# Clearing the expert slots in 13 pieces and loading three modulation matrices one shift later, on the SP queue of an AdaLN attention and MoE kernel

## The chip, the cores and the metric

One NeuronCore of a Trainium2 chip runs the whole kernel as one program. The metric is the device time of one execution in microseconds (us), as the median of several runs.

## The reference

The input is 2 batches of 1024 tokens with 512 features. The layer is modulated attention with a memory term, and then a modulated mixture of experts:

```python
mod = (_silu(L0_c) @ L0_wmod).reshape(L0_c.shape[0], 6, 1, -1)
sa, ca, ga, sb, cb, gb = (mod[:, 0], mod[:, 1], mod[:, 2], mod[:, 3], mod[:, 4], mod[:, 5])
...
h = _layernorm(x, axis=-1) * (1 + ca) + sa
x = x + ga * _L0_attn_ref(h, ...)
h = _layernorm(x, axis=-1) * (1 + cb) + sb
x = x + gb * _L0_ffn_ref(h, ...)
```

The attention has 4 query groups over 8 key heads of width 16. The softmax scores are `scores = einsum('bsqhd,bthd->bqhst', qh, kh) * scale` over all 1024 keys, and their peak has to be subtracted. The expert part sends each token to its best 2 of 8 experts (`jax.lax.top_k(logits, K)`) and adds the weighted expert outputs. `L0_wmod` has six parts of 512 columns; the last three (sb, cb, gb) serve the second layer norm and the expert part only.

## The kernel before, in words

The program has four blocks: `project_and_attend`, `route`, `experts` and `combine`. The change lies in the first, and there on one engine alone: the SP queue, which issues nearly all DMAs of this block in the order in which they are written.

The first stage projects q, k and v in four quarters and stores q and k as a high and a low part in DRAM (`q_parts`, `k_parts`). The second stage, which this case is about, is the attention. It goes over 16 groups `g` (2 batches by 8 key heads, `GROUPS`). A group has 8 steps (`STEPS`): its two halves `c` of 512 queries by four key tiles. A step has four heads `h`. For each head TensorE (PE) does three things in turn: `score` (L889, two products of keys and queries into the arena's score banks, which ScalarE exponentiates at L568), `score_peak` (L823, two products for a group that comes 24 heads later, whose maximum VectorE takes at L687), and `weigh` (L905, eight products of the step before with the values).

The peak is subtracted inside the product: `stack_q` has rows for the negated peaks, the "shift". For half `c` of group `g` PE turns the found peaks round (`turn_shift`, L832), ScalarE copies them out (L529, L530), GpSimd makes the low part (L392), and SP's `load_shift(g, c)` (L310) writes them with four DMAs of 8 KB into `stack_q`. The turn for `(g, 1)` stands in step 2 of group `g`, and that for `(g + 1, 0)` in step 6. The first score of each half (steps 0 and 4) waits for them:

```python
if h == 0 and t == 0:
    pe.wait_ge(shift_loaded, 64 * (2 * g + c + 1))
```

`load_stacks(g)` (L290, L296, L298) loads keys and queries of a group: six DMAs of 32 KB and six of 256 KB, each onto 16 partitions, and for the first three groups two small ones of ones. There are three buffers, so that `load_stacks(g + 2)` is issued when the last score of group `g - 1` is done.

Two other loads stand on the same queue. `wmod_b` takes three parts of `wmod` (3 x 1024 KB); `modulate_rows` (L926) uses them in step 3 of group 1. `slots_x` is the DRAM buffer of 39 tiles of 128 rows into which `route` later scatters tokens; it must be zero before that, and is cleared by a DMA from a row of zeros in SBUF, which GpSimd sets (`zeros_set`). SP's last waits of the block are for `slots_zeroed` and `shift_loaded`.

Of the kernel before, what the change touches and what calls it, by code (L numbers as in the profile page):

```python
# [14 lines left out]
P = 128  # L15
BATCH, SEQ, D = 2, 1024, 512
# [9 lines left out]
SLOT_TILES = 2 * TILES + EXPERTS - 1  # L26
# [139 lines left out]
def project_and_attend(nc, core, m, dram):  # L166
# [35 lines left out]
    wmod_b = core.at(27456, [3, KD, D])  # L202
    sign = core.at(27456, [BATCH, D])
    rows_b = core.at(33600, [D])
    zeros = core.at(34112, [D])
# [12 lines left out]
    def slot_of(p):  # L218
# [24 lines left out]
    wmod_b_loaded, rows_kept, zeros_set, slots_zeroed = (  # L243
        core.sem(n) for n in ("wmod_b_loaded", "rows_kept", "zeros_set", "slots_zeroed"))
# [3 lines left out]
    def part_count(j, n):  # L248
        return 5 * j + min(n, 5)

    def scores_until(s):

        return place["score", s, NQ - 1, 1] + 1

    with nc.Block() as block:
        @block.sync
        def _(sp):
            xs = dram.x.rearrange("(i p) d -> p i d", p=P)
            wm = dram.wmod.rearrange("(k p) (n d) -> n p k d", p=P, n=6)
            sp.dma_start(m.c_cols[:, :], dram.c).then_inc(c_loaded, 16)  # L260
            sp.dma_start(m.mw[:, 0:1], dram.mw.partition_broadcast(P)).then_inc(mw_loaded, 16)
            sp.dma_start(wmod[:, SCALE_A], wm[SCALE_A]).then_inc(wmod_loaded[SCALE_A], 16)
            sp.dma_start(m.x[:, 0:4, :], xs[:, 0:4, :]).then_inc(x_loaded[0], 16)
            sp.dma_start(m.consts[:, :], dram.consts).then_inc(consts_loaded, 16)
            sp.dma_start(wmod[:, SHIFT_A], wm[SHIFT_A]).then_inc(wmod_loaded[SHIFT_A], 16)
            sp.dma_start(wqkv, dram.wqkv.rearrange("(k p) n -> p k n", p=P)).then_inc(wqkv_loaded, 16)
            sp.dma_start(m.x[:, 4:8, :], xs[:, 4:8, :]).then_inc(x_loaded[1], 16)
            sp.dma_start(wmod[:, GATE_A], wm[GATE_A]).then_inc(wmod_loaded[GATE_A], 16)
            sp.dma_start(memn, dram.memn).then_inc(memn_loaded, 16)
            sp.dma_start(m.x[:, 8:16, :], xs[:, 8:16, :]).then_inc(x_loaded[2], 16)  # L270
            sp.dma_start(m.gate[:, :, :], dram.gate.rearrange("(k p) e -> p k e", p=P)).then_inc(m.gate_loaded, 16)

            def store_parts(j, n):
                s = part_count(j, n)
                if n < NQ:
                    to = [dram.q_parts[part, :, j, n, :] for part in (HIGH, LOW)]
                else:
                    to = [dram.k_parts[part, :, j * CHUNK:(j + 1) * CHUNK] for part in (HIGH, LOW)]
                sp.wait_ge(part_high_ready, s + 1)
                sp.dma_start(to[HIGH], part_high[:, s % 2, :].bitcast(F32)).then_inc(part_stored[s % 2], 16)  # L280
                sp.wait_ge(part_low_ready, s + 1)
                sp.dma_start(to[LOW], part_low[:, s % 2, :].bitcast(F32)).then_inc(part_stored[s % 2], 16)

            def load_stacks(g):

                b, h, u = g // NH, g % NH, g % BUFFERS
                for half, row in enumerate(HALVES):
                    keys = slice(b * SEQ + half * CHUNK, b * SEQ + (half + 1) * CHUNK)
                    if g < BUFFERS:
                        sp.dma_start(stack_k[u][row + PARTS_ROWS:row + SHIFTED_ROWS, :].bitcast(F32)  # L290
                                     .rearrange("p (a n) -> p a n", n=P),
                                     m.ones[0:2, None, :].to_broadcast([2, 4, P])).then_inc(stack_loaded[u], 16)
                    for part, (q_from, k_from) in enumerate(((HIGH, HIGH), (HIGH, LOW), (LOW, HIGH))):
                        rows = slice(row + part * DH, row + (part + 1) * DH)
                        of = slice(h * DH, (h + 1) * DH)
                        sp.dma_start(stack_k[u][rows, :].bitcast(F32),  # L296
                                     dram.k_parts[k_from, of, keys]).then_inc(stack_loaded[u], 16)
                        sp.dma_start(stack_q[u][rows, :, :, :].bitcast(F32),  # L298
                                     dram.q_parts[q_from, of, 2 * b:2 * b + 2]).then_inc(stack_loaded[u], 16)

            def load_shift(g, c):

                n, u = 2 * g + c, g % BUFFERS
                sp.wait_ge(unit_free, place["shift", g, c] + 1)
                for half, row in enumerate(HALVES):
                    for part, of in enumerate((shift_high, shift_low)):
                        if part == 1 and half == 0:
                            sp.wait_ge(shift_low_ready, n + 1)
                        to = stack_q[u][row + PARTS_ROWS + part:row + PARTS_ROWS + part + 1, c, :, :]
                        sp.dma_start(to.bitcast(F32),  # L310
                                     of[0:16, n % 2, :].bitcast(F32)).then_inc(shift_loaded, 16)

            for j in range(QUARTERS):
                for n in range(V_BLOCK):
                    store_parts(j, n)
                if j == 1:
                    for u in range(2):
                        sp.wait_ge(part_stored[u], 2 * 16 * 5)
                    load_stacks(0)
            for u in range(2):  # L320
                sp.wait_ge(part_stored[u], 2 * 16 * 10)
            sp.wait_ge(block_psum, QUARTERS * BLOCKS)
            load_stacks(1)
            load_shift(0, 0)
            load_stacks(2)
            sp.wait_ge(mem_added, TILES)
            sp.wait_ge(v_kept, QUARTERS)
            for t in range(3):
                sp.dma_start(wmod_b[:, t], wm[3 + t]).then_inc(wmod_b_loaded, 16)
            sp.wait_ge(zeros_set, 1)  # L330
            sp.dma_start(dram.slots_x.rearrange("(r p) d -> p r d", p=P),
                         zeros[:, None, :].to_broadcast([P, SLOT_TILES, D])).then_inc(slots_zeroed, 16)
            for g in range(GROUPS):
                if g and g + 2 < GROUPS:
                    sp.wait_ge(unit_full, scores_until(STEPS * g - 1))
                    load_stacks(g + 2)
                load_shift(g, 1)
                if g == 1:
                    sp.wait_ge(unit_free, place["rows",] + 1)
                    for t in range(3):  # L340
                        sp.dma_start(dram.mod_b[:, t, :], rows_b[32 * t:32 * t + BATCH, :]).then_inc(rows_kept, 16)
                    sp.wait_ge(rows_kept, 3 * 16)
                    for b in range(BATCH):
                        sp.dma_start(m.mod[:, b, 3:6, :], dram.mod_b[b].partition_broadcast(P)).then_inc(b_spread[b], 16)
                if g + 1 < GROUPS:
                    load_shift(g + 1, 0)
            sp.wait_ge(slots_zeroed, 16)
            sp.wait_ge(shift_loaded, 64 * 2 * GROUPS)

        @block.gpsimd  # L350
# [1305 lines left out]
```

## Time and profile before

| | |
|---|---|
| time before, median of 3 runs | 1854.19 us (1853.07 to 1859.24) |
| the profiled execution's own time | 1853.84 us |
| its span in the profile | 1852.0 us |
| PE busy | 1591.8 us, 86% |
| VectorE (DVE) busy | 932.9 us, 50% |
| ScalarE (ACT) busy | 821.5 us, 44% |
| GpSimd (POOL) busy | 462.5 us, 25% |
| mean granted clock of TensorE | 0.929 of full |

Busy shares are means over the four blocks. What a change in one of them is worth is read from the wait that ends last at that place. A time of an instruction on SP is the time that SP took to issue the DMA, not that of the transfer. "GB/s" is what all 16 DMA engines moved in a stretch.

### The profile page before, as it was taken

The page shows a single profiled execution, that of the slowest core. Times are in us where ns is not written, and L with a number is a line of the kernel's source. Part 1 is how long each engine was busy: PE and PEld are TensorE (multiplying, and loading weights), DVE is VectorE, ACT ScalarE, POOL GpSimd, SP SyncE. Part 2 cuts the span into 40 slices and gives each one's busy share as a digit, 9 for nine tenths or more (in the row PEclk, how much of TensorE's full clock was granted, in tenths as well). Part 3 has the DMA queues.
Part 4 walks back from the last instruction along what each step waited for, and adds up shares of the span by engine and source line. Part 5 has one row for each costly group of instructions (what it writes and reads, how often), then busy time and mean ns, then how long its engine had stood idle before and what let it go on. Part 6 is the DMA issues. An engine that isn't in the chain of part 4 may idle for free. (4 is left out here: it accounts for less than half of the span.)

```text
span 1852.0 us, 28114 instructions
## 1 busy us (share of the span) xinstructions
PE 1591.8 (86%) x10250; PEld 942.5 (51%) x10251; DVE 932.9 (50%) x1064; ACT 821.5 (44%) x1543; POOL 462.5 (25%) x303
## 2 busy tenths in 40 slices
PE   6786739999999999999927099999999999999970
PEld 3565413333333333333315077777777777777740
DVE  5664728999999999999485011111111111111107
ACT  3231328888888888888913011212121212121112
POOL 0132101141111111111160670633606060600015
PEclk9898869999999999999957599999999999999995
DMA  6151774333333333330040561332404040400028
GB/s 217 63 119 57 100 280 75 41 42 41 51 51 53 49 42 41 41 41 3 3 182 0 191 206 67 126 119 74 164 28 164 28 164 28 164 28 29 22 74 306
DMA packets 68081, 165.48 MB, mean 89 GB/s; under 512 B 9954, under 2 KB 12306, under 8 KB 66456
## 3 DMA queue, kind: packets, MB, share of 16 engines
q1 hardware_dynamic: 51640, 127.03, 27.0%
q10 hardware_dynamic: 11232, 20.45, 3.2%
q0 software_dynamic: 5120, 16.78, 2.5%
q8 instruction: 60, 0.98, 0.2%
q14 instruction: 29, 0.24, 0.1%
HBM read 115.43 MB, written 47.72 MB: 88 GB/s over the span
## 5 line engine op out<-in xcount | busy, mean ns | idle before, releaser
L687 DVE TENSOR_REDUCE arena<-psum 128x1 f32<-128x1024 f32 x512 | 624.3, 1221 | 96.7 <-PE psum L823 91.8
L568 ACT ACTIVATE arena<-psum 128x512 f32<-128x512 f32 x1024 | 555.7, 597 | 125.3 <-PE psum L889 107.1
L1354 PE MATMUL psum<-w_parts,xT_parts 128*128 x1872 | 449.7, 396 | 2.9 <-DVE xT_parts L1484 1.7
L1354 PEld LDWEIGHTS psum<-w_parts,xT_parts 128*128 128x128 f32 x1872 | 347.6, 189 | 74.5 <-issue 3.5
L905 PE MATMUL psum<-arena 128*32 128x256 f32 x4096 | 329.8, 394 | 8.9 <-ACT arena L539 8.3
L889 PE MATMUL psum<-stack_q,stack_k 50*128 50x512 f32 x1024 | 269.6, 502 | 31.7 <-DMA stack_q<-shift_low 31.4
L823 PE MATMUL psum<-stack_k,stack_q 48*128 48x512 f32 x1024 | 218.4, 408 | 22.2 <-DVE arena L687 20.5
L889 PEld LDWEIGHTS psum<-stack_q,stack_k 50*128 50x128 f32 x1024 | 105.6, 185 | 246.7 <-ACT arena L568 194.3
L1497 DVE TENSOR_TENSOR hidden<-hidden,psum 128x512 f32<-128x512 f32 x78 | 53.6, 687 | 336.0 <-PE psum L1354 336.0
L1261 POOL TENSOR_TENSOR w_parts<-w_raw,w_parts 128x4096 fp32r<-128x4096 f32 (+1 forms) x24 | 181.0, 7542 | 3.8 <-issue 0.6
L905 PEld LDWEIGHTS psum<-arena 128*32 128x32 f32 x4096 | 82.3, 108 | 183.8 <-issue 123.6
L1490 DVE TENSOR_TENSOR hiddenT_parts<-psum,hiddenT_parts 128x512 fp32r<-128x512 f32 x39 | 26.9, 690 | 263.1 <-ACT hiddenT_parts L1442 263.1
L1259 POOL CAST w_parts<-w_raw 128x4096 fp32r<-128x4096 f32 (+1 forms) x24 | 73.7, 3069 | 335.7 <-DMA w_raw<-in_w 321.9
L1382 PE MATMUL psum<-wo_half,hiddenT 128*128 x312 | 140.2, 592 | 0.0
L1448 ACT COPY y_rows<-psum 128x512 f32<-128x512 f32 x39 | 22.9, 587 | 224.6 <-PE psum L1382 224.6
L392 POOL TENSOR_TENSOR shift_low<-arena,shift_high 16x128 fp32r<-16x128 f32 x32 | 14.2, 442 | 428.6 <-ACT arena L530 428.4
L1378 PE MATMUL psum<-w_parts,hiddenT_parts 128*128 x468 | 116.3, 397 | 1.8 <-DVE hiddenT_parts L1490 1.8
L823 PEld LDWEIGHTS psum<-stack_k,stack_q 48*128 48x128 f32 x1024 | 103.0, 190 | 28.9 <-DVE arena L687 24.8
L1435 ACT ACTIVATE hidden<-psum 128x512 f32<-128x512 f32 x78 | 46.7, 599 | 140.2 <-PE psum L1354 140.2
L1378 PEld LDWEIGHTS psum<-w_parts,hiddenT_parts 128*128 128x128 f32 x468 | 85.0, 188 | 18.0 <-issue 2.1
L1427 ACT CAST xT_parts<-psum 128x512 fp32r<-128x512 f32 x39 | 22.9, 587 | 159.6 <-PE psum L1336 159.6
L1382 PEld LDWEIGHTS psum<-wo_half,hiddenT 128*128 128x128 f32 x312 | 59.0, 189 | 59.1 <-issue 56.1
(152 smaller groups left out, 1170.9 us busy)
## 6 DMA issues: line engine op xcount, KB each, us to landing
w_raw<-in_w SPq DMA_DIRECT2D x16, 2048.0 KB, 8.1
stack_q<-q_parts SPq DMA_DIRECT2D x96, 256.0 KB
slots_x<-arena SPq DMA_DIRECT2D x1, 9984.0 KB, 43.6
x_rows<-slots_x ACTq DMA_DIRECT2D x39, 256.0 KB, 2.7
slots_y<-y_rows ACTq DMA_DIRECT2D x39, 256.0 KB, 2.0
w_raw<-in_wo SPq DMA_DIRECT2D x8, 1024.0 KB, 5.6
wo_half<-in_wo SPq DMA_DIRECT2D x8, 1024.0 KB, 5.1
arena<-in_wmod SPq DMA_DIRECT2D x6, 1024.0 KB, 14.8
```

The costliest lines, as they stand in the source:

```text
L568: nc.scalar.activation(probs[s % 2][:, half, h, :], unit_bank(unit), ACT.Exp, scale=DH ** -0.5).then_inc(unit_free, 1)
L687: nc.vector.tensor_reduce(peaks[:, g % 2, column:column + 1], slots[slot_of(p)].rearrange("p b n -> p (b n)"), AX, ALU.max, negate=True).t ...
L823: last = nc.tensor.matmul(slots[slot_of(p)][:, half, :], stack_q[g % BUFFERS][rows, c, head, s:s + P], stack_k[g % BUFFERS][rows, :], star ...
L889: nc.tensor.matmul(unit_bank(unit + half), stack_k[u][rows, t * P:(t + 1) * P], stack_q[u][rows, c, h, :], start=True, stop=True).then_inc ...
L905: last = nc.tensor.matmul(ps_out[32 * head:32 * head + 32, columns], values[g % 2][:, 4 * half + t, :], probs[s % 2][:, half, head, column ...
L1259: nc.gpsimd.tensor_copy(high, raw)
L1261: nc.gpsimd.tensor_tensor(low, raw, high, ALU.subtract)
L1354: last = nc.tensor.matmul(ps, xT[:, u, x_part, k, :], parts[:, buffer, at:at + CHUNK], start=k + p == 0, stop=k == KD - 1 and p == 2)
L1378: nc.tensor.matmul(ps_y, hiddenT_parts[:, h_part, k, :], parts[:, buffer, at:at + D], start=k + p == 0, stop=False)
L1382: last = nc.tensor.matmul(ps_y, hiddenT[:, k, :], wo[:, buffer, k * D:(k + 1) * D], start=False, stop=k == 3)
L1435: nc.scalar.activation(hidden[:, c], ps_gate[c], ACT.Silu).then_inc(silu_ready, 1)
L1497: nc.vector.tensor_tensor(hidden[:, c], hidden[:, c], ps_up[c], ALU.mult).then_inc(hidden_ready, 1)
```

## The change

The one DMA that clears all 39 slot tiles becomes 13 DMAs of 3 tiles, one for each of the groups 0 to 12. Each stands behind `load_shift(g, 1)`. The stacks of group 2 and the three loads of `wmod_b`, which stood ahead of the loop over the groups, now stand inside it, behind `load_shift(0, 1)`. The waits for `mem_added`, `v_kept` and `zeros_set` stay ahead of the loop.

```diff
+            def clear_slots(g):
+
+                rows = dram.slots_x.rearrange("(r p) d -> p r d", p=P)[:, 3 * g:3 * g + 3, :]
+                sp.dma_start(rows, zeros[:, None, :].to_broadcast([P, 3, D])).then_inc(slots_zeroed, 16)
+
...
             load_stacks(1)
             load_shift(0, 0)
-            load_stacks(2)
             sp.wait_ge(mem_added, TILES)
             sp.wait_ge(v_kept, QUARTERS)
-            for t in range(3):
-                sp.dma_start(wmod_b[:, t], wm[3 + t]).then_inc(wmod_b_loaded, 16)
             sp.wait_ge(zeros_set, 1)
-            sp.dma_start(dram.slots_x.rearrange("(r p) d -> p r d", p=P),
-                         zeros[:, None, :].to_broadcast([P, SLOT_TILES, D])).then_inc(slots_zeroed, 16)
             for g in range(GROUPS):
                 if g and g + 2 < GROUPS:
                     sp.wait_ge(unit_full, scores_until(STEPS * g - 1))
                     load_stacks(g + 2)
                 load_shift(g, 1)
+                if g == 0:
+                    load_stacks(2)
+                    for t in range(3):
+                        sp.dma_start(wmod_b[:, t], wm[3 + t]).then_inc(wmod_b_loaded, 16)
+                if g < SLOT_TILES // 3:
+                    clear_slots(g)
...
-            sp.wait_ge(slots_zeroed, 16)
+            sp.wait_ge(slots_zeroed, 16 * (SLOT_TILES // 3))
```

The first place is the SP queue where the attention begins. `stack_q_62` and `stack_q_63` are the buffers of groups 0 and 1, `stack_k_67` and `stack_q_64` those of group 2; `arena<-in_wmod` is `wmod_b`. SP before, from `load_shift(0, 0)` to `load_shift(1, 0)`, the middle rows of the stack left out:

```order
L310 DMA stack_q_62<-shift_low 1x16x128
L290 DMA stack_k_67<-consts 2x4x128
...
L298 DMA stack_q_64<-q_parts 16x4096
L329 DMA arena<-in_wmod 128x4x512 [waits v_kept,mem_added]
L329 DMA arena<-in_wmod 128x4x512 x2
L331 DMA slots_x<-arena 128x39x512 [waits zeros_set]
L310 DMA stack_q_62<-shift_high 1x16x128 [waits unit_free]
L310 DMA stack_q_62<-shift_low 1x16x128 [waits shift_low_ready]
...
L310 DMA stack_q_63<-shift_high 1x16x128 [waits unit_free]
```

SP after the change, the same place:

```order
L310 DMA stack_q_62<-shift_low 1x16x128
L310 DMA stack_q_62<-shift_high 1x16x128 [waits zeros_set,unit_free,v_kept,mem_added]
L310 DMA stack_q_62<-shift_low 1x16x128 [waits shift_low_ready]
...
L290 DMA stack_k_67<-consts 2x4x128
...
L298 DMA stack_q_64<-q_parts 16x4096
L341 DMA arena<-in_wmod 128x4x512 x3
L316 DMA slots_x<-arena 128x3x512
L310 DMA stack_q_63<-shift_high 1x16x128 [waits unit_free]
```

The four DMAs of `load_shift(0, 1)` have moved ahead of the stack of group 2, of `wmod_b` and of the clear; what is left of these now stands between them and `load_shift(1, 0)`. The second place is the SP queue in group 2, as a piece of the difference; the same piece is there for each of the groups 2 to 12:

```order
 L310 DMA stack_q_64<-shift_high 1x16x128
 L310 DMA stack_q_64<-shift_low 1x16x128
+L316 DMA slots_x<-arena 128x3x512
 L310 DMA stack_q_62<-shift_high 1x16x128 [waits unit_free]
 L310 DMA stack_q_62<-shift_low 1x16x128 [waits shift_low_ready]
```

One DMA of 3 tiles is added between the shift of a group's second half and the shift of the next group's first half. PE, VectorE, ScalarE and GpSimd have the same instructions in the same order as before.

## Rows read from the trace of the kernel before

**Rows 1.** The page: busy time, and the group of the scores (its fifth part).

```profile
PE 1591.8 (86%) x10250; PEld 942.5 (51%) x10251; DVE 932.9 (50%) x1064; ACT 821.5 (44%) x1543; POOL 462.5 (25%) x303
...
L889 PE MATMUL psum<-stack_q,stack_k 50*128 50x512 f32 x1024 | 269.6, 502 | 31.7 <-DMA stack_q<-shift_low 31.4
```

**Rows 2.** Who waited for whom: us in total, times, longest us.

```profile
PE psum L889 <- DMA stack_q<-shift_low: 31.4, 2, 29.7
```

**Rows 3.** Timeline of PE: start us, us, instruction [idle before <-releaser].

```profile
233.22 0.64 PE L905 MATMUL psum<-arena 128*32 128x256 f32 x8
...
234.45 0.64 PE L905 MATMUL psum<-arena 128*32 128x256 f32 x8
...
235.69 0.64 PE L905 MATMUL psum<-arena 128*32 128x256 f32 x8
...
266.03 0.79 PE L889 MATMUL psum<-stack_q,stack_k 50*128 50x512 f32 x2 [29.70 <-DMA stack_q<-shift_low]
...
274.67 0.50 PE L889 MATMUL psum<-stack_q,stack_k 50*128 50x512 f32 x2
...
290.83 0.50 PE L889 MATMUL psum<-stack_q,stack_k 50*128 50x512 f32 x2
```

**Rows 4.** Timeline of SP's issues: start us, us that the issue took.

```profile
210.53 1.90 SPq L310 DMA_DIRECT2D stack_q<-shift_high  x1
...
213.10 0.70 SPq L290 DMA_DIRECT2D stack_k<-consts  x1
...
220.22 1.51 SPq L329 DMA_DIRECT2D arena<-in_wmod  x3
221.77 5.84 SPq L331 DMA_DIRECT2D slots_x<-arena  x1
229.10 26.48 SPq L310 DMA_DIRECT2D stack_q<-shift_high  x1
255.62 2.15 SPq L310 DMA_DIRECT2D stack_q<-shift_low  x1
...
283.07 0.50 SPq L310 DMA_DIRECT2D stack_q<-shift_high  x1
...
284.88 0.59 SPq L310 DMA_DIRECT2D stack_q<-shift_low  x1
290.16 0.34 SPq L296 DMA_DIRECT2D stack_k<-k_parts  x1
```

**Rows 5.** Windows of 2 us: busy us of engines, granted clock, DMA share, GB/s.

```profile
208.00:210.00 2.00, 0.76 (x4) 0.41 (x4) 2.00 (x3) 0.00 (x0) 1.72 (x8) 0.96 0.46 51
210.00:212.00 2.00, 1.27 (x6) 0.29 (x4) 2.00 (x3) 0.00 (x0) 0.15 (x1) 0.50 0.15 19
...
228.00:230.00 2.00, 2.00 (x21) 0.79 (x20) 1.56 (x2) 1.91 (x6) 0.68 (x2) 1.00 0.50 52
230.00:232.00 2.00, 2.00 (x23) 0.78 (x20) 1.98 (x2) 1.43 (x4) 0.00 (x0) 1.00 1.03 291
232.00:234.00 2.00, 2.00 (x24) 0.81 (x24) 1.97 (x3) 1.91 (x4) 0.00 (x0) 1.00 1.08 392
234.00:236.00 2.00, 2.00 (x24) 0.70 (x22) 1.98 (x3) 1.70 (x4) 0.00 (x0) 1.00 1.02 372
...
238.00:240.00 2.00, 0.00 (x0) 0.00 (x0) 0.00 (x0) 0.00 (x0) 0.00 (x0) 1.00 1.06 406
...
260.00:262.00 2.00, 0.00 (x0) 0.00 (x0) 0.00 (x0) 0.00 (x0) 0.00 (x0) 0.50 1.05 410
262.00:264.00 2.00, 0.00 (x0) 0.00 (x0) 0.00 (x0) 0.00 (x0) 0.00 (x0) 0.50 0.80 299
```

**Rows 6.** DMA issues by line: sizes of one, median us to landing.

```profile
stack_q<-q_parts SPq DMA_DIRECT2D x96, 256.0 KB
...
slots_x<-arena SPq DMA_DIRECT2D x1, 9984.0 KB, 43.6
```

**Rows 7.** Line L310, the shift's DMAs: us to landing.

```profile
DMA to landing us min/median/max: 1.8/1.9/34.9
```

**Rows 8.** Windows of 2 us round the stack load that is issued from 290.16.

```profile
294.00:296.00 2.00, 2.00 (x24) 0.81 (x24) 1.98 (x3) 1.85 (x4) 0.00 (x0) 1.00 1.03 123
...
304.00:306.00 2.00, 2.00 (x17) 0.84 (x17) 1.54 (x3) 1.54 (x5) 0.68 (x2) 1.00 0.12 13
```

## The prediction

> **What bounds the kernel now.** I read the page first. PE is busy 86% of the span and no other engine over half [rows 1], so a wait of PE is time of the kernel. The group of the scores (L889) names the wait that matters here: 31.7 us idle, 31.4 of it until a DMA of the shift. Then I read who waited for whom. Those 31.4 us are two waits, and the longest is 29.7 [rows 2]. The other is then 1.7 us, at the very first score, behind `load_shift(0, 0)`, which the change leaves alone.
>
> The timeline of PE shows the place. The last `weigh` before the gap begins at 235.69 and takes 0.64, so PE is done at 236.33; the next score starts at 266.03 [rows 3]. This is step 4 of group 0, the first that needs `load_shift(0, 1)`. The timeline of SP shows why it came late. The first of its four DMAs was issued at 229.10, early enough, but SP had just issued the three `wmod_b` loads (220.22) and the clear (221.77), and its issue took 26.48 us [rows 4]. The windows show a queue that works at its rate all that time: 372 to 392 GB/s while `wmod_b` loads, then 406 to 410 until about 263.5 (the last window moves 299 of 410, so 1.46 of its 2 us) [rows 5]. The clear landed 43.6 us after its issue, at 265.4 [rows 6], and PE went on 0.6 us later. The latest shift DMA landed after 34.9 us, where the median takes 1.9 [rows 7]. So the small transfers stood behind 10 MB of zeros on the same queue, and PE behind them.
>
> The gap costs once more. The granted clock in the windows is 1.00 at 238 to 240 and 0.50 at 260 to 264, 1.2 instead of 2.4 GHz [rows 5]. After it, PE's heads come slowly: from the score at 266.03 to that at 274.67 are four heads, 8.64 us, against 1.24 for one head at full clock (234.45 less 233.22, two `weigh` in turn) [rows 3]. That is 8.64 - 4 x 1.24 = 3.7 us.
>
> **The change, step by step.**
>
> *The first shift goes ahead.* With the change SP has nothing behind `load_shift(0, 0)` but waits. GpSimd's and ScalarE's parts of these are over before 220.22, as SP then passed the first two, and before 221.77 the third [rows 4]. So `load_shift(0, 1)` is issued at 229.10 as now and onto an empty queue. Undisturbed, the fourth DMA follows 1.81 us behind the first (283.07 to 284.88) [rows 4] and lands 1.9 us later [rows 7]: 232.8, that is 3.5 us before PE wants it at 236.33. Even one slow issue as that at 210.53 (1.90 instead of 0.6) leaves 2 us. The wait of 29.7 us goes, and with it the low clock behind it, 3.7 us. Together 33.4.
>
> *What stands behind it comes at the next shift's expense.* The wait that is late next is that for `load_shift(1, 0)`, at step 8. All times after the gap move back by 33.4. Its issue stands at 283.07 now and goes to 249.7. The first score of step 8 stands at 290.83 (the stack load at 290.16 is released by the last score of step 7) [rows 3, 4] and goes to 257.4. Ahead of the four small DMAs now stand, from 229.10 + 1.81 + 0.6 = 231.5 on:
>
> - The stack of group 2. Its data takes long for its size: 6 x 256 KB and 6 x 32 KB are 1.77 MB [rows 6], and the windows have only some 123 GB/s at a full DMA share [rows 8]. Of the same load now, issued from 213.10, the windows see the end at about 229.5 [rows 4, 5]: 16.4 us. The load issued from 290.16 is over at about 304.2 [rows 4, 8]: 14.0 us, without the two DMAs of ones. I take 15.2, the middle, which gives 246.7 (bounds 245.5 and 247.9).
> - `wmod_b`, 3.15 MB at the mean of 392 and 372 GB/s [rows 5]: 8.2 us, to 254.9.
> - The first clear. It is 3/39 of 9984 KB [rows 6], 0.79 MB, at 410 GB/s [rows 5]: 1.9 us, to 256.8.
> - The tail. Now the bulk ends at about 263.5 and PE starts at 266.03 [rows 3, 5]: 2.5 us.
>
> So the shift is there at 259.3, and PE wants it at 257.4. I take a new wait of **2 us**, with bounds of 0.7 and 3.1 from the two stack loads. Issue itself does not bound this: 14 stack DMAs took from 213.10 to 220.2 [rows 4], half of their transfer. The Trainium skill, DMA: Bandwidth & Descriptors, section Anatomy of one DMA (SWDGE path), fits a transfer as about 2.0 us plus its bytes over 436 GB/s. It is a fit for GpSimd's path and not SP's; by it the stack's 1.77 MB would be an estimated 4 us on top of the fixed part, the queue would be empty well before 257.4, and no new wait would come (the first rival). The row disagrees for loads onto 16 partitions, 14 us, and I go by the row.
>
> *The clock at the new wait.* PE stopped at 236.33 and the clock was still 1.00 in the window up to 240 [rows 3, 5]. A wait of 2 us is shorter than that, so I price the clock there at nothing; if it does fall, it costs what four slow heads cost now, 3.7 us.
>
> *The other users.* The stack of group 2 is first wanted in step 10, 24 heads before group 2's first score, some 10 us behind step 8; it is there at about 247. `wmod_b` is wanted in step 3 of group 1 (step 11), three steps behind the 257.4 of step 8, and is there before that. Neither is late. The stack of group 3 is issued when step 7's scores end (257), and lies with 14 us ahead of `load_shift(1, 1)` as in every group now, where PE does not wait: only two waits of this kind are in the whole trace [rows 2].
>
> *The twelve other clears.* Each stands behind `load_shift(g, 1)` and is followed on SP by `load_shift(g + 1, 0)`, half a group later. A half group of 16 heads at 1.24 us is 19.8 us, and a clear moves for 1.9. It costs SP one issue (three `wmod_b` loads took 1.51, so some 0.5 us) [rows 4] in which nothing is due. While the queue moved 372 to 392 GB/s at 232 to 236, PE was busy for the whole of each window at clock 1.00 [rows 5], so a transfer beside it takes nothing from PE. Price nothing; what covers it is the free half group. Without that cover each would cost up to 1.9 us, 23 in all.
>
> **The sum.** 29.7 + 3.7 - 2.0 = 31.4 us. The profiled execution took 1853.84 us (its span is 1852.0), so 1822.4. The median of the runs, 1854.19, is 0.35 above that; I say 1822.5. A difference of 0.3%, 5.6 us, is about what a measurement tells from no change.
>
> **The rivals.**
>
> *No new wait.* If the stack drains faster behind an empty queue, or the small DMAs' tail is shorter, the whole 33.4 stays: 1820.4. For it speaks that it takes only 2 us in a chain of 28 (231.5 to 259.3). Against it are both stack loads: even the quicker gives 0.7. Chance 0.15.
>
> *The new wait is longer and brings the clock down.* Step 8 then waits 3 us or more and four heads run at 1.2 GHz: 33.4 - 3.1 - 3.7 = 26.6, so 1827.2. For it: from 208 to 212 the clock fell from 0.96 to 0.50 while PE was busy for 0.76 and 1.27 of two 2 us windows, so not fully at rest [rows 5], and an SP issue that stalls by 1.3 us as at 210.53 [rows 4] may come in this stretch. Against: at 236.33 the clock outlived over 3 us of full rest. Chance 0.15.
>
> *Slower: the clears hold the shifts of the next group.* Each clear would have to last beyond the free half group and the 3.5 us of slack of the shift behind it, 23 us. To undo the 31.4 us it would have to cost 31.4 / 13 = 2.4 us each on top, so 25.4 us for 0.79 MB decide it, where a clear now moves at 410 GB/s [rows 5]; at the stack's 123 GB/s [rows 8] it would last 6.4. At 26 us each the loss is 13 x 3 - 31.4 = 7.6 us, and the time 1861.4. Chance 0.02.
>
> *It does nothing.* The wait of 29.7 would be found again at step 4 or 8. That needs 30 us of queue ahead of a shift beyond what I counted; there are only 5.7 MB in all ahead of `load_shift(1, 0)`. Time 1852 to 1856. Chance 0.02.
>
> **How the numbers follow.** My forecast (a new wait between 0.7 and 3.1 us at full clock) has 0.62, and its own range is 1821 to 1824. The rivals take 0.34. The last 0.04 is for a stall somewhere behind that nothing shows, still faster. The range reaches to both near rivals and a little past the second, 1818.5 to 1828.5. Faster 0.96, same 0.02, slower 0.02.
>
> **What would show it right or wrong.** In the changed trace the wait of L889 for the shift falls from 31.4 to about 3.7 (1.7 at the start, 2 at step 8, near 257 us). SP's issue of L310 at about 229.1 takes 0.5. The clock is 1.00 from 224 on. `load_shift(1, 0)` is issued near 249.7 and lands near 259. The windows show 120 GB/s from 233 to 247, then some 10 us near 390. The 13 clears land each within 3 to 4 us, the first excepted, and no L889 waits behind them. The forecast is wrong if `load_shift(0, 1)` still lands after 236.33, if step 8 waits over 3 us, or if PE's heads from 275 on come slower than 1.24 us.

## The result, and the profile after

The changed kernel takes 1830.46 us in the median of four runs (1825.16 to 1831.87), beside 1856.72 us of the kernel before in the same comparison; the ratio is 0.9854, with a 95% interval of 0.9824 to 0.9884. That is 26.3 us faster where I forecast 31.4, and 2 us outside my range. The two profiled executions differ by less: 1853.84 and 1830.59 us, 23.25 apart. The profiled execution of before lies 2.9 us under its median. A ratio leaves out executions that took over 1.5% more than the quickest of the same kernel; this concerns two of the six of bulk_on_act_padded below and no others.

The page of the changed kernel, and its list of who waited for whom, answer to [rows 1, 2]. The wait for the shift has not gone to 3.7 us but to 7.2, of which 5.4 in one piece:

```profile
PE 1592.5 (87%) x10250; PEld 941.5 (51%) x10251; DVE 933.6 (51%) x1064; ACT 820.8 (45%) x1543; POOL 462.1 (25%) x303
...
L895 PE MATMUL psum<-stack_q,stack_k 50*128 50x512 f32 x1024 | 270.8, 504 | 7.5 <-DMA stack_q<-shift_low 7.2
```

```profile
PE psum L895 <- DMA stack_q<-shift_low: 7.2, 2, 5.4
```

The timeline of SP in the changed kernel (start us, us that the issue took) answers to [rows 4]:

```profile
230.53 0.51 SPq L310 DMA_DIRECT2D stack_q<-shift_high  x1
...
232.34 1.19 SPq L310 DMA_DIRECT2D stack_q<-shift_low  x1
233.57 0.71 SPq L290 DMA_DIRECT2D stack_k<-consts  x1
...
240.62 1.52 SPq L341 DMA_DIRECT2D arena<-in_wmod  x3
242.19 7.24 SPq L316 DMA_DIRECT2D slots_x<-arena  x1
251.04 1.40 SPq L310 DMA_DIRECT2D stack_q<-shift_high  x1
...
258.13 0.34 SPq L296 DMA_DIRECT2D stack_k<-k_parts  x1
```

The shift of step 4 is issued into an empty queue in 0.51 us, not 26.48. It is there in time: of the two waits above one is the first score (1.74 us) and one is step 8, so PE goes through step 4 without one. The next shift, at 251.04, stands behind the stack, `wmod_b` and the first clear. The timeline of PE answers to [rows 3]:

```profile
258.24 0.64 PE L911 MATMUL psum<-arena 128*32 128x256 f32 x8
264.30 0.79 PE L895 MATMUL psum<-stack_q,stack_k 50*128 50x512 f32 x2 [5.42 <-DMA stack_q<-shift_low]
...
266.45 0.79 PE L895 MATMUL psum<-stack_q,stack_k 50*128 50x512 f32 x2
```

This is step 8. PE rests for 5.42 us, and its heads then come every 2.15 us. The windows of 2 us (busy us of PE, PEld, DVE, ACT, POOL, then granted clock, DMA share, GB/s) answer to [rows 5]:

```profile
222.00:224.00 2.00, 2.00 (x16) 0.70 (x12) 1.07 (x2) 1.08 (x2) 0.00 (x0) 0.50 0.00 0
...
226.00:228.00 2.00, 2.00 (x20) 0.70 (x12) 1.06 (x2) 0.86 (x3) 0.00 (x0) 0.50 0.00 0
...
248.00:250.00 2.00, 2.00 (x18) 0.73 (x19) 1.97 (x3) 1.69 (x4) 0.00 (x0) 1.00 0.43 43
250.00:252.00 2.00, 2.00 (x21) 0.79 (x20) 1.56 (x2) 1.91 (x6) 0.44 (x1) 1.00 1.01 256
...
258.00:260.00 2.00, 0.88 (x12) 0.16 (x8) 1.57 (x2) 1.08 (x2) 1.45 (x2) 1.00 1.05 399
260.00:262.00 2.00, 0.00 (x0) 0.00 (x0) 0.00 (x0) 0.00 (x0) 0.00 (x0) 1.00 1.33 304
262.00:264.00 2.00, 0.00 (x0) 0.00 (x0) 0.00 (x0) 0.00 (x0) 0.00 (x0) 0.66 1.15 149
264.00:266.00 2.00, 1.70 (x12) 0.70 (x12) 0.44 (x1) 0.82 (x2) 0.00 (x0) 0.50 1.05 129
```

Two things are to be seen. The stack's data ends near 249.5 (43 GB/s before, 256 behind), and the clock is at 0.50 behind the new wait. And at the start of the attention, long before any of the moved DMAs, the clock stays at 0.50 until 228, while PE is busy in full windows; in the profile of before it was back at 1.00 by 224:

```profile
224.00:226.00 2.00, 2.00 (x24) 0.68 (x22) 1.75 (x2) 1.85 (x4) 0.00 (x0) 1.00 1.01 118
```

**A ledger.** What follows needs the low clock as a number. For each window of 2 us between the first and the last score I took (1 - clock) / 0.5 times PE's busy time in it; the sum is the time for which PE worked at 1.2 GHz, called low work from here on. A head takes 2.16 us there (8.64 / 4) and 1.24 at full clock, so each such microsecond costs 1 - 1.24 / 2.16 = 0.43. The first and last start of the score's products, before and after:

```profile
L889 PE MATMUL psum<-stack_q,stack_k x1024: 491/499/794, 214.5 to 925.8; 50*128 50x512 f32 x171
```

```profile
L895 PE MATMUL psum<-stack_q,stack_k x1024: 490/499/793, 213.1 to 903.2; 50*128 50x512 f32 x171
```

Before: 711.3 us, of which 29.7 waiting and 17.7 of work at low clock (7.5 us lost), leaves 674.1. After: 690.1, less 5.4, less 24.0 of low work (10.2 lost), leaves 674.5. The two sums close on the same number, so the wait and the low clock are the whole difference in this stage: 29.7 + 7.5 against 5.4 + 10.2, 21.6 us. With the first score 1.4 us earlier this is 23.0 of the 23.25 between the executions.

### The profile page after: what moved, and what is told of

The parts are those of the page before. It is cut to its first block and busy times, and to the rows that moved or that the text cites. A ratio compares the mean times of both kernels' runs of the same rounds, so it can differ in the third digit from the quotient of the medians.

```text
span 1828.8 us, 28127 instructions
## 1 busy us (share of the span) xinstructions
PE 1592.5 (87%) x10250; PEld 941.5 (51%) x10251; DVE 933.6 (51%) x1064; ACT 820.8 (45%) x1543; POOL 462.1 (25%) x303
## 5 line engine op out<-in xcount | busy, mean ns | idle before, releaser
L829 PEld LDWEIGHTS psum<-stack_k,stack_q 48*128 48x128 f32 x1024 | 103.6, 191 | 29.7 <-DVE arena L693 24.8
## 6 DMA issues: line engine op xcount, KB each, us to landing
arena<-in_wmod SPq DMA_DIRECT2D x6, 1024.0 KB, 15.4
```

Source lines behind the costliest of these rows:

```text
L829: last = nc.tensor.matmul(slots[slot_of(p)][:, half, :], stack_q[g % BUFFERS][rows, c, head, s:s + P], stack_k[g % BUFFERS][rows, :], star ...
```

## The experiments

Sixteen runs followed the result, two of them of the changed kernel itself. In every one I read the wait, the low clock and the ledger; a table of all stands at the end. Times are medians, and each has the kernel before beside it in its own comparison (1856.6 to 1860.3 us).

**Only the later loads moved away (wmod_behind_next_shift).**

```diff
                 if g == 0:
                     load_stacks(2)
-                    for t in range(3):
-                        sp.dma_start(wmod_b[:, t], wm[3 + t])...
...
                 if g + 1 < GROUPS:
                     load_shift(g + 1, 0)
+                if g == 0:
+                    for t in range(3):
+                        sp.dma_start(wmod_b[:, t], wm[3 + t])...
```

> The three modulation loads (3.15 MB) stand behind the shift of group 1's first half, not ahead of it; the rest is the changed kernel. Queue theory (PE's wait at step 8 is the drain of all that was issued ahead of that shift on the same queue): some 8 to 9 us less stand ahead, so the wait of 5.4 us at step 8 is gone, the clock stays 1.00 there, and about 9 us are saved against the changed kernel: near 1821. Rival (the shift is slow because the DMA engines are shared with any large transfer or with the clear's writes, wherever it stands): the wait stays above 3 us. The stack of group 3 then stands behind the modulation loads; if it pushes the shift of group 1's second half beyond its need, a wait shows at step 12.

Measured: 1835.29 us (1824.48 to 1845.34), ratio 0.9874 (0.9832 to 0.9915). The wait at step 8 is gone, and the time is not near 1821. The profiled execution worked 43.7 us at low clock, until 258. With slow heads PE came to step 8 some 13 us later, so the vanished wait proves nothing here for the queue theory, which is that PE's wait is the time to drain all that was issued ahead of that shift on the same queue.

**Only the split (pieces_alone).** The stack, `wmod_b` and the order are as before; 13 clears.

```diff
             load_shift(0, 0)
+            load_stacks(2)
...
+            for t in range(3):
+                sp.dma_start(wmod_b[:, t], wm[3 + t])...
```

> Only the split: 13 clears, one behind each group's second shift, but the stack of group 2 and the modulation loads stay ahead of the first group's second shift, as before the change. Queue theory: at step 4 the modulation loads end near 237.7, the shift is there about 2.5 us later, PE wants it at 236.3, so it waits some 4 us; no wait at step 8. With the clock kept the time is near 1824.5, with four slow heads near 1828. Rival (the move is what removed the 29.7 us): the wait at step 4 stays over 10 us and the time over 1835.

Measured: 1831.02 us (1828.65 to 1852.76), ratio 0.9873 (0.9827 to 0.9918). Its waits:

```profile
PE psum L894 <- DMA stack_q<-shift_low: 4.7, 2, 3.7
```

The wait at step 4 is 3.7 us with slow heads behind it, where some 4 were expected, and the profiled execution took 1828.65, as forecast for that case. The match is luck in part: the shift was there 1.6 us later than I took (PE went on at 241.79), and PE, slowed at the start, came to step 4 1.8 us later than in before (238.14). The median is 3 us above the forecast. In the medians the split alone does what the whole change does, with the small wait at step 4 instead of step 8.

**Only the move (move_alone).** One clear of 39 tiles behind `load_shift(0, 1)`.

```diff
-                if g < SLOT_TILES // 3:
-                    clear_slots(g)
+                if g == 0:
+                    sp.dma_start(dram.slots_x.rearrange("(r p) d -> p r d", p=P),
+                                 zeros[:, None, :].to_broadcast([P, SLOT_TILES, D]))...
```

> Only the move: the stack of group 2, the modulation loads and one clear of all 39 tiles stand behind the first group's second shift. Queue theory: 36 more tiles, 9.4 MB at 410 GB/s or 23 us, stand ahead of the shift of group 1's first half, so the wait at step 8 is 5.4 + 23 = 28 us and the time near 1853, as before the change. Rival (the small shift passes a long clear, or a wait at step 8 is hidden in part by work PE can do ahead): under 1845.

Measured: 1858.92 us (1852.18 to 1870.65), ratio 1.0007 (0.9981 to 1.0033). Moving without splitting gains nothing. The wait at step 8 was 22.6 us and not 28, again with a low clock ahead of it (until 246).

**No clear ahead of the second shift (clears_from_group_1).** The clears go with groups 1 to 13.

```diff
-                if g < SLOT_TILES // 3:
-                    clear_slots(g)
+                if 0 < g < 1 + SLOT_TILES // 3:
+                    clear_slots(g - 1)
```

> The 13 clears go with groups 1 to 13, so no clear stands ahead of the shift of group 1's first half; the rest is the changed kernel. Queue theory: the wait at step 8 shrinks by the clear's 1.9 us from 5.4 to about 3.5. If a wait of that length keeps the clock, 3.7 us more are saved and the time is near 1825; if not, near 1828.7. Rival (the clear's writes to DRAM are what is slow, as the tail was 0.9 us longer than I took): the wait falls to 2 us or less.

Measured: 1831.52 us (1826.86 to 1835.36), ratio 0.9842 (0.9811 to 0.9873). No wait at step 8, but with 50.2 us of work at low clock in the profile: neither theory was tested.

So the low clock had to be taken out first. The next four kernels fill PE's rest ahead of the attention with products of 384 columns into the output bank `ps_out`, which is not in use yet; their results are overwritten by the first `weigh`.

```diff
+            def keep_warm(n):
+                for _ in range(n):
+                    nc.tensor.matmul(ps_out[:, 0:3 * P], m.ident, m.consts[:, 0:3 * P], start=True, stop=True)
             for p in range(IN_FIRST_STAGE + 2, LEAD):
                 score_peak(p)
+                keep_warm(1)
             pe.wait_ge(v_kept, QUARTERS)
+            keep_warm(3)
```

> The kernel before, with nine added products of 384 columns on PE (one behind each of the last six lead peaks, three behind them) into the output bank, which nothing uses yet; their results are overwritten. They fill PE's idle time from about 205 to 213. Clock theory: TensorE's clock falls at 208 to 212 since PE rests there, and stays at 1.2 GHz into the attention for 9 to 50 us, differently in each execution; filled, it stays at 2.4 and the time falls by the slow heads, some 6 us or more (1847 to 1850 against a median of 1858), with less spread. Rival (the clock falls whatever PE does there, or the added products delay the peaks): no gain or up to 3 us slower.

> The changed kernel with the same nine added products. Clock theory: no slow heads at the start, so PE reaches step 8 earlier against the queue only as far as the shift of the first half does, the wait at step 8 is again near 5.4 us with four slow heads behind it: near 1824 instead of 1830.5. Rival (the spread is from elsewhere): 1830.

> The kernel with the modulation loads behind the shift of group 1's first half, with the nine added products. Queue and clock theory together: no wait at step 8, no slow heads at the start or behind it, so 5.4 + 3.7 less than the changed kernel padded: near 1815. The queue theory alone is read from it: PE reaches step 8 at full pace, so if the shift were slow for another reason than what is issued ahead of it, a wait above 2 us would show now, which slow heads hid in the version without padding.

For the fourth, the three loads and the first clear are issued by ScalarE:

```diff
                         if k == 2:
                             keep_shift(g, 1)
+                            if g == 0:
+                                for t in range(3):
+                                    act.dma_start(wmod_b[:, t], ...)
+                                act.dma_start(... slots_x ..., 3 tiles of zeros)
```

> The padded changed kernel, but the three modulation loads and the first clear are issued by ScalarE's queue, at the same point of the program (behind the copy of the first group's second shift); the shifts and stacks stay on SP's queue. If a transfer waits only for what is ahead of it on its own queue, the shift of group 1's first half has only the stack of group 2 ahead of it and is there in time: no wait at step 8, near 1817 with some 2 us lost on ScalarE for issuing. Rival (all queues share the engines so that the small DMAs wait for the bulk as before): a wait of 3 us or more at step 8, near 1824.

Measured: before_padded 1859.16 us (1852.61 to 1866.71), ratio 1.0004 (0.9979 to 1.0030). changed_padded 1839.46 (1836.03 to 1843.57), ratio 0.9898 (0.9854 to 0.9941): its median is 9 us above that of the changed kernel, though the intervals of the two ratios just overlap. wmod_later_padded 1828.54 (1824.37 to 1840.02), ratio 0.9856 (0.9810 to 0.9902). bulk_on_act_padded 1838.25 (1822.51 to 1859.49; 1831.83 in the four that its ratio counts), ratio 0.9841 (0.9782 to 0.9900). The forecast times failed on all four. The profiles say why: the added products held the clock at 1.00 until 220, but it fell at 221 to 224 instead, in the first four heads, which have no `weigh` beside them, and in two of the four again behind a wait (27 us of low work in before_padded, 29 in changed_padded). And the last three products made PE late: in changed_padded they run from 214.83 to 217.68, and the first score, which waits for nothing else by then, starts at 217.61. One result stands: wmod_later_padded, with 6.8 us of low work, had no wait for a shift at all, and took 678.0 us from the first to the last score in its profile, which was its quickest execution.

**The same kernel again (changed_again, changed_again_2).** No edit; two more profiles of the changed kernel.

> The changed kernel once more, unaltered, for its profile. In the ten profiles so far the time from the first to the last score is 674 to 675 us plus the waits for the shift plus 0.43 of the time for which PE is busy at 1.2 GHz, and that low time was 7 to 50 us. If its length is settled anew in each execution, it differs here by more than 5 us from the 24.0 us of the first profile, and the sum of the three terms holds. If the order of the DMAs settles it, it is 24 us again.

> The same as the run before it: a third profile of the changed kernel, with the same two readings.

Measured: 1832.17 and 1831.94 us. One row from each of the three profiles of this same program, the 100 us from 213 on (the third number from the right is the clock): the first profile, then the two new ones.

```profile
213.00:313.00 100.00, 93.55 (x764) 35.79 (x764) 76.06 (x66) 73.02 (x142) 6.40 (x12) 0.87 0.47 101
```

```profile
213.00:313.00 100.00, 96.03 (x740) 36.32 (x740) 79.93 (x68) 70.28 (x140) 9.51 (x20) 0.83 0.46 101
```

```profile
213.00:313.00 100.00, 98.06 (x744) 36.71 (x744) 77.15 (x67) 70.76 (x138) 6.41 (x12) 0.80 0.47 101
```

The low work was 24.0, 30.7 and 37.3 us. So the order of the DMAs alone does not settle its length; it differs between executions of one program. In both new profiles it lasted beyond 250 from the start, PE reached step 8 late, and there was no wait there: the changed kernel has either the wait of 5.4 us with low clock behind it, or a long low stretch ahead that hides it. The ledger gives 674.2 and 674.3.

**The clock held through the first step (changed_warm, wmod_later_warm).** The products behind the six peaks stay, the last three go, and each head of step 0 gets one.

```diff
             pe.wait_ge(v_kept, QUARTERS)
-            keep_warm(3)
...
                     if s:
                         weigh(s - 1, h // 2, h % 2)
+                    else:
+                        keep_warm()
```

> The changed kernel with ten added products of 384 columns on PE into the output bank, which is not in use yet: one behind each of the last six lead peaks, and one for each head of step 0, where the weighing of a step before is missing. The profiles show the clock fall once at 208 to 212 and, where the nine earlier products bridged that, at 221, in the first heads. Clock theory: with both places filled the clock is 1.00 from the first peak to step 8; the wait there is 5 to 6 us with slow heads behind it; time 1823 to 1829 with the length of that stretch. Rival (the clock falls in the first steps whatever PE adds): a stretch at 1.2 GHz again before step 4, time 1830 to 1840.

> The kernel with the modulation loads behind the shift of group 1's first half, with the same ten added products. Clock and queue theory together: no wait for a shift and no low clock in the attention, so 674.5 us from the first to the last score, and the time near 1818 in every run, with a spread under 4 us. Rival: the clock falls in the first steps again in some or all runs, and the times spread from 1820 to 1840 as in the version padded at one place only.

Measured: changed_warm 1834.70 us (1828.96 to 1840.32), ratio 0.9868 (0.9844 to 0.9891); wmod_later_warm **1819.36 us (1818.27 to 1823.51), ratio 0.9787 (0.9764 to 0.9809)**, faster than both kernels. The same window, of changed_warm and of wmod_later_warm:

```profile
213.00:313.00 100.00, 94.29 (x762) 34.53 (x761) 76.31 (x65) 72.40 (x141) 6.41 (x12) 0.90 0.47 101
```

```profile
213.00:313.00 100.00, 98.58 (x884) 37.00 (x882) 88.60 (x76) 83.69 (x162) 8.53 (x15) 1.00 0.59 115
```

In both the clock held from the first peak on. changed_warm kept it up to the wait at step 8, 4.9 us, and then worked 19.3 us at low clock, where I had counted on some 9 as in the first profile; its median is 5.7 us above my upper guess. In wmod_later_warm there is no wait and no low clock in the attention, and its executions lie within 5 us of each other, those of its unpadded relatives (the changed kernel and wmod_behind_next_shift) within 7 and 21. The pair differs only in the place of `wmod_b`, by 15.3 us in the medians: in the two profiles the wait of 4.9 us and 0.43 x 19.3 = 8.3 us of clock behind it make 13.2 of 14.4. Both have 677.7 to 677.9 in the ledger, some 3.3 above the others. I put this down to the four products of 0.85 us in step 0.

**The parts of the wait at full pace.** With the clock held, the last four kernels measure what the low clock had hidden.

> The version whose clears go with groups 1 to 13, with the ten added products of the warm versions, so that PE comes to step 8 at full pace. Queue theory: the padded changed kernel waits 4.9 us there with wmod_b and the first clear ahead of the shift; without the clear's 1.9 us it waits 3.0. Rival (the tail behind the clear's writes to DRAM is what was underestimated): under 2 us, as the tail goes with the clear. Where the clock stays 1.00 behind that wait, a wait of 3 us is free of slow heads.

> One clear of 39 tiles behind the first group's second shift, with the ten added products. Queue theory: 9.4 MB more than in the padded changed kernel stand ahead of the shift at 410 GB/s, 23 us, so the wait at step 8 is 4.9 + 23 = 28 us, and the time near 1855 to 1860. It was 22.6 us without the added products, which the theory puts down to the slow heads ahead of it. Rival (22.6 is what such a queue costs, since a long clear moves faster than I take): 23 again.

> The three modulation loads and the first clear on ScalarE's queue, with the ten added products. In the version padded at one place only PE did not wait at step 8, but came there 17 us late by slow heads, so it told nothing. At full pace: if a transfer waits only for what is ahead on its own queue, no wait at step 8, and a time near 1820 (1819.4 of the version with the later loads, and up to 2 us for issuing on ScalarE). Rival (queues share the engines, the small DMAs wait with the bulk): 2 us or more at step 8.

> The fastest version so far, but the four products added in step 0 have 128 columns instead of 384. In that version the time from the first to the last score was 677.9 us, 3.4 above the 674.5 of the others, which I put down to four products of 0.85 us. With 128 columns, 0.3 us each, they fit beside the exponentials that bound step 0: 675, and a time near 1816.5 if the clock still stays at 2.4 GHz. Rival (too little work, the clock falls at 221 as it did with nothing there): slow heads again in some or all executions, 1820 to 1835.

The edits are those shown above with the ten products; in wmod_later_light those of step 0 have 128 columns.

Measured: move_alone_warm 1860.66 us (1850.31 to 1867.89), ratio 1.0008 (0.9986 to 1.0030), with this wait:

```profile
PE psum L900 <- DMA stack_q<-shift_low: 28.3, 1, 28.3
```

28 was expected: the wait is what stands ahead on the queue, and the 22.6 us before were shorter for the slow heads ahead of them (PE came to step 8 at 267.8 there, at 258.9 here). clears_from_1_warm took 1828.91 us (1823.35 to 1844.82), ratio 0.9861 (0.9825 to 0.9896). Its timeline of PE at step 8, and its windows:

```profile
255.06 0.64 PE L915 MATMUL psum<-arena 128*32 128x256 f32 x8
257.81 0.50 PE L899 MATMUL psum<-stack_q,stack_k 50*128 50x512 f32 x2 [2.12 <-DMA stack_q<-shift_low]
```

```profile
256.00:258.00 2.00, 0.19 (x2) 0.19 (x4) 0.39 (x1) 0.01 (x1) 0.51 (x1) 1.00 0.69 151
258.00:260.00 2.00, 2.00 (x18) 0.58 (x17) 1.23 (x1) 1.43 (x3) 0.00 (x0) 0.84 1.14 148
260.00:262.00 2.00, 2.00 (x14) 0.69 (x12) 1.22 (x1) 0.92 (x3) 0.00 (x0) 0.50 1.24 148
```

The wait is 2.1 us, between the two theories (3.0 and under 2): the clear is worth its 1.9 us and 0.9 more, and I can't say from these runs what the 0.9 is. More telling is the clock: PE rested for 2.12 us, was at work again at 257.81, and the clock still fell, for 10.2 us of work.

bulk_on_act_warm took 1831.10 us (1829.39 to 1832.88), ratio 0.9849 (0.9824 to 0.9875), 11 us over what I expected. ScalarE's four issues held its exponentials up for 3.1 us, PE rested for 2.3, and the clock fell at 239, again with PE back at work:

```profile
237.20 2.06 ACT L572 ACTIVATE arena<-psum 128x512 f32<-128x512 f32 x4 [3.11 <-issue]
```

```profile
PE psum L905 <- ACT arena L572: 2.3, 1, 2.3
```

```profile
238.00:240.00 2.00, 2.00 (x15) 0.64 (x15) 1.23 (x1) 1.45 (x4) 0.00 (x0) 0.83 1.05 355
```

There was no wait at step 8, but by the time of that shift the DMA windows were empty (12 GB/s at 262 to 264), so this run does not decide whether a second queue lets a small transfer pass. The Trainium skill, DMA: Bandwidth & Descriptors, section Issuing engines are not separate DMA queues, says that DMAs of all issuing engines run on the same 16 DMA engines and that issuing from several saves only the sequencer's time for it. Here it cost 3.1 us on ScalarE instead.

wmod_later_light took 1821.04 us (1818.81 to 1826.38), ratio 0.9802 (0.9775 to 0.9829). I expected 1816.5 and 675 in the ledger. The clock stayed at 1.00 also with 128 columns, and the ledger fell, but only to 676.4; the median is no better than 1819.36 and the two intervals overlap.

The ledger of all kernels (us; scores = first to last start of a score):

| kernel | first score | scores | wait at step 4 or 8 | work at low clock | scores less wait less 0.43 x low |
|---|---|---|---|---|---|
| before | 214.5 | 711.3 | 29.7 | 17.7 | 674.1 |
| changed | 213.1 | 690.1 | 5.4 | 24.0 | 674.5 |
| changed_again | 219.5 | 687.3 | 0 | 30.7 | 674.2 |
| changed_again_2 | 215.4 | 690.2 | 0 | 37.3 | 674.3 |
| wmod_behind_next_shift | 214.4 | 692.6 | 0 | 43.7 | 674.0 |
| pieces_alone | 214.5 | 686.5 | 3.7 | 19.1 | 674.7 |
| move_alone | 215.7 | 714.2 | 22.6 | 41.4 | 674.0 |
| clears_from_group_1 | 212.7 | 695.3 | 0 | 50.2 | 673.9 |
| before_padded | 219.3 | 715.8 | 26.1 | 33.8 | 675.3 |
| changed_padded | 217.6 | 696.2 | 6.2 | 36.0 | 674.6 |
| wmod_later_padded | 217.0 | 678.0 | 0 | 6.8 | 675.1 |
| bulk_on_act_padded | 220.7 | 694.0 | 0 | 44.4 | 675.1 |
| changed_warm | 213.6 | 690.8 | 4.9 | 19.3 | 677.7 |
| wmod_later_warm | 213.5 | 677.9 | 0 | 0 | 677.9 |
| clears_from_1_warm | 213.1 | 684.1 | 2.1 | 10.2 | 677.6 |
| move_alone_warm | 216.3 | 711.3 | 28.3 | 12.8 | 677.5 |
| bulk_on_act_warm | 219.9 | 685.0 | 0 | 10.2 | 680.6 |
| wmod_later_light | 214.3 | 676.4 | 0 | 0 | 676.4 |

The last column is one number, 673.9 to 675.3, for every kernel without products in step 0, and 677.5 to 677.9 for those with four of 384 columns; bulk_on_act_warm has the 3.1 us of ScalarE on top. One clear or 13 makes no difference in it. Two parts of the time lie outside the ledger and vary too: the first score came at 212.7 to 220.7 us, and from the last score to the end of the span it was 923.6 to 927.9.

## Why the prediction was wrong

The mechanism of the gain was right. Three terms of the sum failed: the new wait at step 8 was taken as 2 us and is 5.4; the clock behind it was priced at nothing and cost 3.7; and the low clock at the start, held as it was, cost 2.7 more.

**The first shift goes ahead: right.** It was issued in 0.51 us and there before step 4; the 29.7 us are gone, and the low clock behind them. pieces_alone and move_alone_warm show the cause: without the 36 other tiles on the queue the wait at step 4 is 3.7 us, and with them moved along it comes back as 28.3 us at step 8.

**The wait that comes next: right in place, wrong in size.** I named step 8 and 2 us; it is 5.4. The four terms of that queue, as predicted and as the rows have them:

| term | predicted | measured |
|---|---|---|
| first shift DMA to the first stack DMA | 2.4 | 3.0 (230.53 to 233.57; one issue took 1.19) |
| stack of group 2 | 15.2 | 15.9 (to about 249.5) |
| `wmod_b` and the first clear | 10.1 | 11.3 (to about 260.8, where their 3.93 MB are through) |
| tail, from there to PE's start | 2.5 | 3.5 (to 264.30) |

Each is longer, none by much, together 3.5 us, and the wait is 3.4 longer. (PE came to step 8 at 258.88, 1.5 us behind the forecast; the first shift was issued 1.4 behind it.) I had taken the middle of two stack loads and a tail seen once, and called 0.7 to 3.1 the bounds, though only one term was given any spread. The middle was a mistake of its own: 16.4 us is a load with `wmod_b` behind it, as the one to be forecast, and 14.0 one with nothing behind it. Where one follows the other the queue does not go straight on. From 234 to 248 the windows of the changed kernel move 1.79 MB, which is all of the stack, and yet 248 to 250 shows 43 GB/s and 250 to 252 only 256, before the 376 of the next. I count the break with the stack; what it is, no run here shows. Nor is it shown why the tail is 1.0 us longer. The stack of group 3, issued from 258.13, already moves in it, at 149 GB/s from 262 to 264, where the tail of before had an empty queue. The fit by which there would have been no wait at all (the Trainium skill, DMA: Bandwidth & Descriptors, section Anatomy of one DMA, made for GpSimd's path) was further off for this load: its estimated 4 us are 16 here, as in the row of before.

**The clock at the new wait: wrong.** I priced it at nothing, since the clock outlived over 3 us of rest in the profile of before. The step failed by reading the state during the rest as if it were the state after it: in clears_from_1_warm a rest of 2.1 us and in bulk_on_act_warm one of 2.3 are followed by a fall when PE is at work again. So the 2 us that I forecast would not have been free either. In the changed kernel the longer wait let the fall come within it (0.66 at 262 to 264, PE back at 264.30). It cost 8.6 us of low work, 3.7 us, in the changed kernel's profile, and 19.3 us of low work in changed_warm. My second rival had this mechanism and 1827.2, but gave it 0.15, and priced a low stretch by the only length I had seen, four heads.

**What I did not see: the start of the attention.** I let everything ahead of step 4 stand as it was in one execution, and so put a difference there at nothing. The low work there was 9.0 us in the profile of before (17.7 less 8.7 behind the gap) and 15.4 after (24.0 less 8.6), which is 2.7 us of time. Its length is random at least in part, as the changed kernel has 15.4, 30.7 and 37.3 us of it in three profiles. Whether the change also lengthens it is not shown: the two unpadded profiles with the stack of group 2 issued ahead of the attention have 9.0 (before) and 13.1 (pieces_alone), the six with it moved 15.4 to 50.2, and no run takes the two apart.

There is more to this term than its length. In the kernel before a low clock at the start that ends ahead of step 4 costs nothing, as PE only comes later to a wait whose end the queue sets. before_padded shows what a late PE does there: it came to step 4 5.2 us later than in before and waited 3.6 us less, the queue being 1.7 us later too.

```profile
PE psum L895 <- DMA stack_q<-shift_low: 26.1, 1, 26.1
```

With the wait gone the slow heads at the start count; only those behind the issue of the first shift are still set off against the wait at step 8. This is also one reason why padding did not speed up the kernel before. A wait that is taken away lays bare what it had covered.

Summed: 31.4 less 3.4 less 3.7 less 2.7 is 21.6, and with the first score 1.4 us earlier 23.0, against 23.25 in the profiles. By the medians it is 26.3; most of the 3 us between the two is that the profiled execution of before was 2.9 us quicker than its median.

**The other users and the twelve other clears: right.** No other wait for a shift in the profile, and the ledger has the same number for one clear and for 13. They landed in 3.8 us in the median, as here in the line of the clears:

```profile
DMA to landing us min/median/max: 3.7/3.8/20.7
```

**Slower, and does nothing:** neither came, for this change. move_alone and move_alone_warm show that the second would have been the result of the move without the split, as the 23 us of the other 36 tiles then stand ahead of step 8.

## What to carry to other kernels

A small transfer that PE waits for should have nothing large issued ahead of it on its queue for as long as it takes to drain; ask for each such transfer, and not only the one that waits now, what stands ahead of it once the load is moved. Look, too, at what a wait covers: slow work ahead of it costs nothing as long as the wait is there, and everything once it is gone. A short wait of PE can be dearer than it looks: what the profile books behind it as slow products belongs to it, so price a wait of 2 us together with a low stretch (10.2 us of low work behind each of the two that were seen). Where one profile is all there is, treat the length of a low clock as a spread and not as a constant; a ledger of span less waits less low work came out the same within 1.4 us for twelve profiles, where the executions of one kernel scatter over 3 to 24.

## What the runs showed of the hardware

With PE at work, the clock stayed at 1.2 GHz for stretches of 6.0 us (pieces_alone, behind its wait) to 50.2 us of work (clears_from_group_1, at the start), and for 15.4, 30.7 and 37.3 us at the start in three executions of one program. Rests of PE of 2.1 and 2.3 us in the attention were followed by such a stretch, though the clock was still 1.00 when PE went on. Work that filled the rests ahead kept it at 2.4 GHz through the attention in both profiles of the versions without a wait (wmod_later_warm, wmod_later_light). An issue can take long behind much that is still to move on the same queue: 26.48 us for 8 KB before, and 7.24 us for the first clear of 3 tiles behind the stack and `wmod_b`, where the median clear takes 0.58. Six loads of 256 KB and six of 32 KB onto 16 partitions moved at some 110 GB/s (1.77 MB in 15.9 us), where loads onto 128 partitions moved at 376 to 399.
